# Order of the score matmuls of a head pair in the block attention of the first stage

### What does this kernel compute?

```python
qkv = lax.conv_general_dilated(xp, conv_w, window_strides=(1,), padding='VALID', ...) + conv_b
q, k, v = jnp.split(qkv, 3, axis=-1)
qb = q.reshape(N * BLOCKS, block_len, WIDTH)        # block_len 128, WIDTH 128
...
qh = jnp.einsum('bsd,dhk->bshk', qb, wq) + bq       # 8 heads, 64 wide
kh = jnp.einsum('bsd,dhk->bshk', kb, wk) + bk
vh = jnp.einsum('bsd,dhk->bshk', vb, wv) + bv
scores = jnp.einsum('bqhk,bshk->bhqs', qh * scale, kh)
scores = jnp.where(causal[None, None], scores, -1e9)
attn = jax.nn.softmax(scores, axis=-1)
ctx = jnp.einsum('bhqs,bshk->bqhk', attn, vh)
...
x = x + attn_a(layernorm(x));  x = x + ffn(layernorm(x));  x = x + attn_b(layernorm(x));  x = x + ffn(layernorm(x))
```

### What was edited?

Within a pair, the loop over blocks is now outside the loop over heads: block 0 of head 0, block 0 of head 1, block 1 of head 0, and so on. The matmuls, their operands and their banks are the same. Each bank's semaphore is still raised by the last block of its head, which for head 0 is now the matmul before the last of the pair.

```diff
-                    for h, out in enumerate(fill(("s", j, 0), ("s", j, 1))):
-                        rows = slice(64 * h, 64 * h + 64)
-                        for t in range(TT):
+                    outs = fill(("s", j, 0), ("s", j, 1))
+                    for t in range(TT):
+                        for h, out in enumerate(outs):
+                            rows = slice(64 * h, 64 * h + 64)
                             done = pe.matmul(
                                 out[:, tile(t)], qh[j % 2][rows, tile(t)], kh[j % 2][rows, tile(t)], start=True, stop=True
                             )
-                        done.then_inc(bank_filled, 1)
+                            if t == TT - 1:
+                                done.then_inc(bank_filled, 1)
```

### What does the profiler show before the change?

One profiled execution on the slowest core, in us unless ns is written; L12 is line 12 of the kernel. 1 busy time (PEld: TensorE's weight loads), 2 busy tenths in 40 slices (PEclk: granted clock), 3 DMA queues, 4 the chain that ended last, 5 costly groups with the idle time before them and its releaser, 6 DMA issues. The chain is left out here.

```text
span 2863.8 us, 41039 instructions
## 1 busy us (share of the span) xinstructions
PE 2655.2 (93%) x12304; PEld 1646.7 (57%) x12304; DVE 1605.8 (56%) x3751; ACT 1091.6 (38%) x2488; POOL 624.5 (22%) x537
## 2 busy tenths in 40 slices
PE   6999998699799998799999999999999999796999
PEld 5777776487577776444444444444444443375787
DVE  4555555567343321767766676767766664133764
ACT  3444544111022121055555555555555456311111
POOL 1334332223034231111111111111111111001321
PEclk9999999899899999599999999999999999898999
DMA  4111210332345554713233333322333320382342
GB/s 116 45 45 44 76 41 30 104 132 88 130 156 165 167 176 147 126 37 59 62 61 61 62 67 67 61 51 47 63 60 62 56 56 8 97 221 98 107 132 74
DMA packets 374713, 247.45 MB, mean 86 GB/s; under 512 B 276016, under 2 KB 282800, under 8 KB 374576
## 3 DMA queue, kind: packets, MB, share of 16 engines
q1 hardware_dynamic: 372400, 237.66, 31.9%
q0 software_dynamic: 2176, 8.39, 0.9%
HBM read 153.47 MB, written 92.27 MB: 86 GB/s over the span
## 5 line engine op out<-in xcount | busy, mean ns | idle before, releaser
L1779 ACT ACTIVATE exps_b<-banks_b 128x512 f32<-128x512 f32 (+3 forms) x1280 | 611.7, 531 | 578.7 <-PE banks_b L1697 564.2
L1797 DVE TENSOR_REDUCE piece_peaks_b<-banks_b 128x1 f32<-128x512 f32 (+3 forms) x1152 | 659.8, 598 | 299.6 <-PE banks_b L1663 292.7
L1715 PE MATMUL banks_b<-exps_b,values_b 128*33 128x512 f32 (+3 forms) x2560 | 598.4, 549 | 0.0
L1663 PE MATMUL banks_b<-keys_b,queries_b 96*128 96x512 f32 (+3 forms) x1280 | 522.5, 436 | 19.7 <-DMA keys_b<-kT 17.8
L1663 PEld LDWEIGHTS banks_b<-keys_b,queries_b 96*128 96x128 f32 x1280 | 241.3, 197 | 424.8 <-DVE piece_peaks_b L1797 223.2
L1631 POOL TENSOR_TENSOR exps_b<-exps_b,since_b 128x256 f32<-128x256 f32 x256 | 186.1, 727 | 1045.6 <-ACT exps_b L1779 1045.3
L1697 PE MATMUL banks_b<-queries_b,keys_b 97*128 97x512 f32 (+3 forms) x1280 | 385.4, 381 | 21.7 <-ACT exps_b L1779 13.5
L1697 PEld LDWEIGHTS banks_b<-queries_b,keys_b 97*128 97x128 f32 x1280 | 236.4, 194 | 90.1 <-ACT exps_b L1779 37.6
L1715 PEld LDWEIGHTS banks_b<-exps_b,values_b 128*33 128x33 f32 x2560 | 96.0, 110 | 188.4 <-issue 164.7
L1003 ACT ACTIVATE xT_high_e<-banks_e 128x512 fp32r<-128x512 f32 x64 | 34.4, 602 | 282.6 <-PE banks_e L197 282.6
L396 POOL TENSOR_TENSOR probs_a<-probs_a,over_sums_a 128x512 f32<-128x512 f32 x64 | 65.9, 1040 | 294.9 <-DVE over_sums_a L722 294.9
(11 more groups left out here) (251 smaller groups left out, 4342.3 us busy)
## 6 DMA issues: line engine op xcount, KB each, us to landing
queries_b<-qT SPq DMA_DIRECT2D x192, 128.0 KB, 3.0
keys_b<-kT SPq DMA_DIRECT2D x192, 128.0 KB, 3.1
x_e<-x SPq DMA_DIRECT2D x16, 1024.0 KB, 6.0
result_e<-x SPq DMA_DIRECT2D x16, 1024.0 KB, 5.5
x_a<-x SPq DMA_DIRECT2D x8, 1024.0 KB, 7.5
result_a<-x SPq DMA_DIRECT2D x8, 1024.0 KB, 5.4
x<-result_a SPq DMA_DIRECT2D x8, 1024.0 KB, 4.3
x<-result_e SPq DMA_DIRECT2D x8, 1024.0 KB, 7.4
```

Source lines behind the costliest of these rows:

```text
L1663: pe.matmul(banks[:, piece_bank(n), 0:width], queries[e][0:ROWS, h, tile(i)], keys[e][0:ROWS, h, CHUNK * k : CHUNK * k + width], start=Tru ...
L1715: last = pe.matmul(banks[64 * h : 64 * h + WITH_SUM, PRODUCTS + c % 2, CHUNK - width :], values[e][:, j, h, :], exps[u % KEPT][:, h, 0:wid ...
L1779: act.activation(exps[u % KEPT][:, h, 0:width], banks[:, score_bank(u, h), 0:width], ACT.Exp, scale=B_SCALE).then_inc(exp_done[h], 1)
L1797: last = dve.tensor_reduce(piece_peaks[:, h, i, k : k + 1], banks[:, piece_bank(n), 0:before], AX.X, ALU.max)
```

### How long did it take before?

| | |
|---|---|
| time, median of 3 (us) | 2868.46 (2866.81 to 2870.78) |
| the profiled execution (us) | 2865.49 |
| its span (us) | 2863.8 |
| PE busy | 2655.2 (93%) |
| VectorE, ScalarE, GpSimd busy | 56%, 38%, 22% |
| granted TensorE clock, mean | 0.956 |
| first stage | about 0 to 510 of the span |
| score matmuls | 8 chunks x 4 pairs x 8 = 256, each two instructions in the trace: 512 |

### What happened to the run time?

New time over old: 0.9958, so close to no change.

| | before | after |
|---|---|---|
| time, median of 6 each (us) | 2871.74 (2866.81 to 2874.88) | 2858.61 (2857.34 to 2861.97) |
| ratio, 95% interval | | 0.9958 (0.9946 to 0.9969) |
| profiled execution (us), span | 2865.49, 2863.8 | 2861.97, 2860.3 |

The kernel became 0.42% faster by the ratio, about 12 us (8.9 to 15.5 us by the interval); the two medians differ by 13.1 us. About 18 us were forecast, and the median of 2858.61 us lies 0.6 us above the stated range. The kernel before was run again beside the changed one, hence its second median.

What follows compares the result with a forecast made beforehand. The prediction took TensorE to bound the first stage. Shorter score bursts, 28 x 0.6 = 17 us, plus under 1 us in the last chunk, gave about 18 us off: 2850.5 us, range 2846 to 2858.

Steps and rivals of the forecast that it cites:

- the sign and the mechanism: Score bursts of the first stage: alternating heads makes every block an overlapping border of row halves; faster by over 0.2%, chance 0.90.
- 0.6 us off for each of the 28 pairs: Chunks where TensorE is saturated: each pair's score burst shrinks from 1.71 to about 1.1 us, 17 us in all.
- a microsecond less on TensorE there is almost a microsecond off the end: First stage: TensorE bounds it, busy 53.2 us of each 54 us, VectorE only 30.9 us.
- a bank of head 0 that comes hardly earlier: Last chunk: VectorE's chain from head 0's bank decides, ready only slightly earlier; 4 x 0.15 us.
- the last chunk: Four pairs without convolution to fill waits, where VectorE's chain decides: 4 x 0.15, under 1 us off.
- the 1.09 us of the contexts: Context burst of one pair, 16 instructions alternating between column halves; the score burst was expected to shrink to about 1.1 us.
- reading of the border: Handover from head 0 to head 1: last and first weight loads 10 ns apart, against about 107 ns within a head.
- the cost of a score instruction: TensorE's first stage: a score instruction costs 107 ns, a context 70 ns, though both stream 128 columns and last 285 ns.
- head 0 is not delayed: Score burst: head 0's last block issues within a burst ending at 1.1 us; VectorE starts 1.19 us after the burst does.
- the strongest way to no gain: Score loads of 128 columns share one path; scores stay at 107 ns, time about 2870 us; chance of within 0.2%: 0.07.

### Why the forecast had the sign and the mechanism right and the size too large

**Main cause of the outcome.** The kernel took 0.9958 of its time (0.9946 to 0.9969), about 12 us less, because the score matmuls of two heads, which lie in different halves of the array's rows, now run side by side: the 16 instructions of a pair take 1.16 us instead of 1.71. With the same alternating order and banks, but both matmuls of a block reading the same row half (head 0's scores twice, head 1's left out), they took 2.05 us and the kernel became 0.42% slower (1.0028 to 1.0055). The Trainium skill, "TensorE: Matmul & The Clock Gate", Part 3 on packing small matmuls, says that matmuls in distinct row groups run concurrently, with starts about 4 ns apart. The trace agrees that they run side by side, with starts 6 to 7 ns apart (medians over the bursts), and the gain of the whole burst is 2.05 / 1.16 = 1.8.

**Only three of four pairs earn anything.** This was the step that failed: the forecast took 0.6 us off for each of the 28 pairs in the seven chunks where TensorE is nearly always busy, since "a microsecond less on TensorE there is almost a microsecond off the end". From the first score burst of the first chunk to that of the last, 405.40 us before, 11.6 us were saved, that is 21 x 0.55: three pairs in each of seven chunks. The first pair's scores stand at the head of a chunk, ahead of value matmuls, the third of which needs a PSUM bank that VectorE has to empty first (it takes the low part of the turned input from it), and VectorE comes to that only after it has masked both heads and taken their peaks. The last instruction of head 0 starts 0.88 us into the burst in either order, so VectorE begins to mask 1.2 us into it in either order; head 1's scores come earlier, but find VectorE still busy with head 0's. So the third value matmul starts 5.43 us after the burst in either order, and TensorE just waits longer: 6.4 instead of 2.6 us in seven chunks. With the first pair alone alternating, the way through the seven chunks was 0.05 us longer than before and the kernel took 1.0002 of its time (0.9991 to 1.0013). With the first pair's peaks left out of VectorE's chain (the score of the first key in their place), alternating saved 14.9 us over the same way instead of 11.6, so nearly all 28 pairs counted; in the whole time that pair of kernels differed by 0.44% (2861.06 and 2848.47 us), too little apart from 0.42% to show it alone. The forecast had named this very mechanism, a bank of head 0 that comes hardly earlier, but applied it to the last chunk alone; the wait itself, 0.37 us a chunk, stood in the trace of before.

**The saving of a pair was 0.55 us, not 0.6.** The forecast took the 1.09 us of the contexts, where the matmuls alternate between column halves, and that was a little quick: the 16 instructions start in eight pairs, and a first gap of 0.21 us, six of 0.11 and the 0.27 us of the last instruction make 1.16. Its reading of the border was wrong too, without harm to the sum: two loads close together were taken for the last of head 0 and the first of head 1, the one place of overlap. They were head 0's seventh and head 1's second; three loads of head 1 had started beside head 0's last three, within 4 ns each.

**The last chunk gave nothing.** The forecast had under 1 us from it. Instead 1.0 us of the lead was lost there, between the starts of its second and third score bursts, so that the stage ended 10.6 us earlier. The second burst fell into a stretch of half the clock (the granted clock was 0.53 in these 3.6 us) and took 2.08 us:

```profile
460.60:464.20 3.60, 3.10 (x22) 2.87 (x23) 0.95 (x2) 0.45 (x1) 0.00 (x0) 0.53 0.57 218
```

In the trace of before the clock was at half from 474.4 to 481.2 us, between the bursts of the second and the third pair, and TensorE was idle for 2.2 us of it. With the first pair's peaks left out the alternating order lost 1.0 us at the same place against head after head, again with a burst of 2.08 us at half the clock. That the clock is the whole reason was not shown.

**What the forecast had right.** Sign and mechanism, the cost of a score instruction (74 ns of the engine after, 107 before; the contexts, from which it was forecast, had 70), and that head 0 is not delayed. What it held the strongest way to no gain, that the loads of 128 weight columns share one path, fell: in the alternating order the loads of the two heads also start 6 to 7 ns apart.

**The sum with the right terms.** 21 pairs x 0.55 = 11.6, less 1.0 in the last chunk, 10.6 us, against the 18 forecast. The measured 12 us (8.9 to 15.5) hold that. Of the 8.1 us between the forecast 2850.5 and the measured 2858.61 us, 3.3 come from the base, whose median was 2868.46 us then and 2871.74 us beside the changed kernel; the other 4.8 are the forecast 18 less the 13.1 us by which the medians differ.

### To carry to other kernels

Where two small matmuls contract over different row halves, interleave them one by one; head after head they overlap only at the border, here in three starts of eight. Before multiplying a saving by its count, take each place where the pattern occurs and ask what TensorE waits for next: where that wait hangs on an engine whose start does not move, the saving is worth nothing, however high the engine's busy share. To learn whether a start moves, find the instruction that releases it (here head 0's last block) and look where the new order puts it.

### What was not expected of the hardware?

Head after head, the two row halves overlapped in three starts: the first three loads of the second head started beside the last three of the first. And a load does overlap with a running matmul of the same row half: with one row half alone, loads of 0.19 us started every 0.11 us beside matmuls of 0.27 us (the trace models the ends of matmuls, and times their starts). The idle time ahead of a matmul understates a stall: 2.6 us were shown at the third value matmul, and with VectorE's chain cut by two peaks a chunk 6.6 us came back, there and at the query projection behind it.
